# Edge weights kept in PSUM and two scaled vectors written to PSUM by ScalarE, in the second message passing of a graph network

## What was changed

The product of the two factors is written back to the `pws` bank, and the later products with it are formed there, in place. ScalarE no longer scales the three vector components in `scaled` but in `factor`, after its copy of `pwf`: the first goes to SBUF, the other two to the columns 128 to 383 of the `pwf` bank that it has just copied. VectorE takes them from there. The `pws` and `pwf` banks are free for TensorE only when the message is done. The same numbers are computed with the same count of instructions.

```diff
-        xs, xd = s.sb("xs", [P, 2, D]), s.sb("xd", [P, 2, 3 * P])
-        dot, x0w = s.sb("dot", [P, 2, P]), s.sb("x0w", [P, 2, P])
+        xs, xd = s.sb("xs", [P, 2, D]), s.sb("xd", [P, 2, P])
+        dot = s.sb("dot", [P, 2, P])
...
                 def message(b, k):
...
-                    ws, msgs = w[:, par, :], msg[:, par, :]
+                    ws, msgs = pws[par][:], msg[:, par, :]
...
                     vec.wait_ge(s_xs, t + 1)
-                    st.did(vec.tensor_tensor(dot[:, par, :], xd[:, par, 0:P], xd[:, par, P:2 * P], ALU.add))
                     vec.wait_ge(s_wf, t + 1)
-                    vec.tensor_tensor(ws, pws[par][:], ws, ALU.mult).then_inc(s_w2, 1)
+                    vec.tensor_tensor(ws, ws, w[:, par, :], ALU.mult).then_inc(s_w2, 1)
+                    vec.wait_ge(s_xd, t + 1)
+                    st.did(vec.tensor_tensor(dot[:, par, :], xd[:, par, :], pwf[par][:, P:2 * P], ALU.add))
+                    vec.wait_ge(s_w2, t + 1)
                     st.wait()
-                    st.did(vec.tensor_tensor(dot[:, par, :], dot[:, par, :], xd[:, par, 2 * P:3 * P], ALU.add))
-                    vec.wait_ge(s_w2, t + 1)
+                    st.did(vec.tensor_tensor(dot[:, par, :], dot[:, par, :], pwf[par][:, 2 * P:3 * P], ALU.add))
                     need(vec, s_seg, t - 1)
-                    st.did(vec.tensor_tensor(x0w[:, par, :], x0, ws[:, P:2 * P], ALU.mult))
                     st.did(vec.tensor_tensor(three(msgs[:, P:D]), three(xs[:, par, P:D]),
                                              ws[:, 2 * P:3 * P].unsqueeze(1).broadcast_to([P, 3, P]), ALU.mult))
+                    st.did(vec.tensor_tensor(ws[:, P:2 * P], x0, ws[:, P:2 * P], ALU.mult))
                     st.did(vec.tensor_tensor(msgs[:, 0:P], xs[:, par, 0:P], ws[:, 0:P], ALU.mult))
                     vec.wait_ge(s_st, DV * t + 2)
-                    st.did(vec.tensor_tensor(dot[:, par, :], dot[:, par, :], ws[:, 3 * P:D], ALU.mult))
+                    st.did(vec.tensor_tensor(ws[:, 3 * P:D], dot[:, par, :], ws[:, 3 * P:D], ALU.mult))
                     vec.wait_ge(s_st, DV * t + 4)
                     for c in range(3):
                         m = msgs[:, P * (c + 1):P * (c + 2)]
-                        vec.scalar_tensor_tensor(m, x0w[:, par, :], sh[:, t, 1 + c:2 + c], m, ALU.mult, ALU.add)
+                        vec.scalar_tensor_tensor(m, ws[:, P:2 * P], sh[:, t, 1 + c:2 + c], m, ALU.mult, ALU.add)
                     st.wait()
-                    vec.tensor_tensor(msgs[:, 0:P], msgs[:, 0:P], dot[:, par, :], ALU.add).then_inc(s_msg, 1)
+                    vec.tensor_tensor(msgs[:, 0:P], msgs[:, 0:P], ws[:, 3 * P:D], ALU.add).then_inc(s_msg, 1)
...
                 def scaled(b, k):
...
-                    act.activation(xs[:, par, :], srow[:, (EU * b + k) % S, 3 * P:SW], ACT.Copy, scale=sh[:, t, 0:1])
-                    for c in range(3):
-                        ins = act.activation(xd[:, par, P * c:P * (c + 1)], srow[:, (EU * b + k) % S, P * (4 + c):P * (5 + c)], ACT.Copy,
-                                             scale=sh[:, t, 1 + c:2 + c])
-                    ins.then_inc(s_xs, 1)
+                    act.activation(xs[:, par, :], srow[:, (EU * b + k) % S, 3 * P:SW], ACT.Copy, scale=sh[:, t, 0:1]).then_inc(s_xs, 1)
...
                 def factor(b, k):
...
                     act.activation(w[:, par, :], pwf[par][:], ACT.Copy).then_inc(s_wf, 1)
+                    act.wait_ge(s_wf, t + 1)
+                    for c in range(3):
+                        ins = act.activation(pwf[par][:, P * c:P * (c + 1)] if c else xd[:, par, :], srow[:, (EU * b + k) % S, P * (4 + c):P * (5 + c)], ACT.Copy,
+                                             scale=sh[:, t, 1 + c:2 + c])
+                    ins.then_inc(s_xd, 1)
...
                 def weights(b, k):
...
-                    need(pe, s_w2, t - 1)
+                    need(pe, s_msg, t - 1)
```

More of the change, by code:

```diff
@@ L1924, in edges1 @@
         s_add = [s.sem(f"added{k}") for k in range(R)]
-        s_prod, s_ip, s_ipT, s_h, s_soft, s_hid, s_wm, s_wf, s_w2, s_xs, s_st, s_same, s_msg, s_seg, s_row = (s.sem(n) for n in (
-            "pair_products", "inner", "innerT", "hidden_sums", "soft_steps", "hidden", "weight_products", "factors", "edge_weights", "scaled",
+        s_prod, s_ip, s_ipT, s_h, s_soft, s_hid, s_wm, s_wf, s_w2, s_xs, s_xd, s_st, s_same, s_msg, s_seg, s_row = (s.sem(n) for n in (
+            "pair_products", "inner", "innerT", "hidden_sums", "soft_steps", "hidden", "weight_products", "factors", "edge_weights", "scaled", "scaled_vectors",
             "steps", "same", "messages", "sums", "rows"))
```

## The computation

```python
edge_dst, edge_src = (edge_index[0], edge_index[1])
...
w = ssp(edge_attr @ W_f1) @ W_f2 * (ssp(s0 @ W_s1) @ W_s2)
w1, w2, w3, w4 = jnp.split(w, 4, axis=-1)
x0e, x1e = split_irreps(x[edge_src])
sh0, sh1 = (edge_sh[:, 0], edge_sh[:, 1:4])
out0 = w1 * x0e * sh0[:, None] + w4 * (jnp.einsum('eum,em->eu', x1e, sh1) / jnp.sqrt(3.0))
out1 = w2[:, :, None] * x0e[:, :, None] * sh1[:, None, :] + w3[:, :, None] * x1e * sh0[:, None, None]
edge_feat = merge_irreps(out0, out1)
out = jax.ops.segment_sum(edge_feat, edge_dst, num_segments=old_x.shape[0])
```

## The kernel as it stood

| | |
|---|---|
| measured time, median of 3 | 5198.11 us (5186.95 to 5206.11) |
| profiled execution | 5193.99 us, span 5191.9 us |
| granted TensorE clock, mean | 0.931 |
| busy over the span | PE 86%, DVE 72%, POOL 59%, ACT 40% |
| first gather of the stage issued | 2900.74 us |

### Its profile

How to read it: one execution, slowest core, us unless ns; L and a number is a source line. 1 busy time by engine, 2 the same in 40 slices (tenths; PEclk the granted TensorE clock), 3 DMA queues, 4 the chain that set the end, 5 groups by cost and what they waited for, 6 DMA issues and landing times. The chain is left out here.

```text
span 5191.9 us, 61416 instructions
## 1 busy us (share of the span) xinstructions
PE 4466.3 (86%) x16601; PEld 2321.9 (45%) x16601; DVE 3724.5 (72%) x9358; ACT 2083.7 (40%) x4527; POOL 3082.0 (59%) x2739
## 2 busy tenths in 40 slices
PE   6887887888868888895987699999999999999967
PEld 3334552222234444453655344444444555455543
DVE  6621227888888888774865488888888888888874
ACT  1111112222223333111325466666666666666630
POOL 0665655666656666400332488888888888888810
PEclk9998998888889999996998799999999999999988
DMA  4223115666656666305656788898898888888864
GB/s 150 70 73 113 37 37 164 179 182 177 179 146 181 180 181 182 83 25 212 191 175 231 229 215 211 207 212 213 210 207 213 206 209 200 206 204 205 204 153 140
DMA packets 361844, 881.31 MB, mean 170 GB/s; under 512 B 67295, under 2 KB 119502, under 8 KB 361257
## 3 DMA queue, kind: packets, MB, share of 16 engines
q0 software_dynamic: 216464, 662.10, 51.1%
q1 hardware_dynamic: 132639, 188.67, 11.2%
q10 hardware_dynamic: 12426, 26.88, 1.4%
HBM read 663.42 MB, written 214.45 MB: 169 GB/s over the span
## 5 line engine op out<-in xcount | busy, mean ns | idle before, releaser
L2016 POOL DMA_INDIRECT mid_acc<-m_out,m_il x416 | 739.9, 1779 | 142.0 <-issue 112.8
L956 PE MATMUL m_pm<-m_vrow,m_same 128*128 128x512 f32 x880 | 519.3, 676 | 122.3 <-DVE m_vrow L897 88.0
L2006 POOL DMA_INDIRECT m_drow<-mid_drow,m_ig x416 | 471.2, 1133 | 250.9 <-issue 116.7
L427 POOL DMA_INDIRECT mid_slots<-sort_rec,f_row x416 | 408.6, 982 | 326.5 <-PE f_acc L614 147.2
L805 PE MATMUL s_pq<-queries_q,s_same 128*128 x880 | 495.2, 694 | 103.6 <-ACT s_same L775 37.2
L730 POOL DMA_INDIRECT s_krow<-mid_att_rows,s_ix x440 | 416.3, 946 | 251.5 <-issue 119.5
L881 POOL DMA_INDIRECT m_vrow<-mid_att_rows,m_ix x440 | 418.6, 951 | 229.5 <-PE m_pm L957 131.2
L2006 POOL DMA_INDIRECT m_srow<-mid_srow,m_ig x416 | 447.6, 1076 | 126.8 <-issue 121.6
L2406 PE MATMUL m_pm<-m_msg,m_same 128*128 128x512 f32 x832 | 471.6, 649 | 54.3 <-DVE m_msg L2100 21.2
L2398 PE MATMUL m_pws<-m_w,m_hid 32*128 32x512 f32 x832 | 466.1, 640 | 27.8 <-DVE m_hid L2063 16.1
L2399 PE MATMUL m_pwf<-m_w,m_hid 32*128 32x512 f32 x832 | 468.9, 643 | 0.0
(11 more groups left out here) (384 smaller groups left out, 8686.7 us busy)
## 6 DMA issues: line engine op xcount, KB each, us to landing
mid_att_rows<-f_rows SPq DMA_DIRECT2D x75, 256.0 KB
mid_ys<-e_y SPq DMA_DIRECT2D x57, 256.0 KB
e_line<-in_src_lines POOLq DMA_DIRECT2D x52, 256.0 KB
m_line<-in_src_lines SPq DMA_DIRECT2D x104, 128.0 KB
m_xT<-mid_xhT SPq DMA_DIRECT2D x100, 128.0 KB
g_a<-mid_acc SPq DMA_DIRECT2D x50, 256.0 KB, 3.7
keep_w<-in_w SPq DMA_DIRECT2D x16, 512.0 KB
s_krow<-mid_att_rows,s_ix POOLq DMA_INDIRECT x440
```

The costliest lines, as they stand in the source:

```text
L427: pool.indirect_dma_start(io["slots"], bass.IndirectOffsetOnAxis(ap=sort.row[:, e:e + 1], axis=0), sort.rec[:, e, :], None,).then_inc(s_pu ...
L956: pe.matmul(pm[k % 4][:, 0:D], mine, vrow[:, k % SS, :], start=True, stop=True)
L2006: pool.indirect_dma_start(row, None, table, bass.IndirectOffsetOnAxis(ap=ig[:, n, t:t + 1], axis=0),).then_inc(s_g[t % S], 16)
L2016: pool.indirect_dma_start(io["acc1"][k % NACC], bass.IndirectOffsetOnAxis(ap=il[:, t:t + 1], axis=0), out[:, k % R, :], None, compute_op=A ...
```

## On the chip

Slower: a run takes 1.3% more time than it did.

The changed kernel takes 5273.52 us (median of 7 runs, 5263.25 to 5274.82) against 5203.57 us (8 runs): a ratio of 1.0132, 95% interval 1.0118 to 1.0146, about 70 us slower.

What follows compares the result with a forecast made beforehand. The prediction took GpSimd to set the stage's pace, about 4.9 us per tile, with TensorE right behind it. It added 0.04 us a tile, 17 us, for TensorE's new wait and came to 5215 us, range 5140 to 5290.

Steps and rivals of the forecast that it cites:

- TensorE's wait for the finished message: Weights of tile k+1 need message k-1 finished, not only its factor product; estimated 0.2 us more idle a tile.
- within half a per cent: Predicted outcome for the whole kernel's time, chance 0.42, against 0.20 for faster and 0.38 for slower.
- the spare time of TensorE: TensorE's idle 17 us in 400, 0.21 us a tile, absorbs most new waiting; only 0.04 us a tile added.
- strongest way to a clear loss: TensorE's weights meet an unfinished message in one tile of four, losing 1.28 us: 133 us, less half, near 5265 us.
- the surplus of 0.31 us a tile: GpSimd's gathers exceed those of the first message passing; put down to transfers, so none of a possible 128 us taken off.
- the three ScalarE copies behind the factor: Moving ScalarE's three copies behind the copy of the factor leaves them off the pace; no cost added.
- the additions behind the product: One more wait between the two additions in VectorE's message, 0.1 us a tile, within VectorE's idle 62 us of 400.

## Looking back

### Why the prediction was right in its direction and too small in its size

**The main cause is TensorE's wait for the finished message.** The prediction forecast a small loss, 5215 us with a range of 5140 to 5290, and named this wait as what costs; 5273.52 us lies in the range, but the loss was forecast as 17 us (5198.11 to 5215) and measured as about 70, and the outcome that it held most likely, within half a per cent, did not come. Changing only that wait in the kernel before gave a ratio of 1.0109 (1.0074 to 1.0143), and the whole change 1.0132 (1.0118 to 1.0146). With the edge weights back in SBUF, so that TensorE may go on after the second addition of the message, the loss was gone (0.9979). Keeping the weights in PSUM with ScalarE's copies back at their old place was as slow as the change (1.0139). The `pws` bank holds the weights until the last step of the message, so with two banks TensorE can't run ahead of VectorE.

**The step that failed: the spare time of TensorE.** The prediction estimated 0.2 us more idle a tile and let all but 0.04 us of it vanish in the 0.21 us that TensorE was idle already. In the half of the stage with keys and values the idle time grew nearly in full, from 0.21 to 0.38 us a tile. From 3000 to 3900 us TensorE's idle time ahead of the sums stayed (24.6 us before, 23.0 after), and that ahead of the weight products rose from 15.0 to 43.3 us, of which 28.9 us for the message: 28.9 us over 174.7 tiles are 0.17 us a tile, just the growth. The old idle pieces were waits of their own, for the hidden layer and for the copy of the sums, and they took in none of the new one. In the half with queries the step held better: there the old idle time was mostly a wait of the sums for the message (13.1 us from 4100 to 4800 us), the new wait for the message (25.6 us, 0.18 us a tile) took its place, and the idle time grew by only 0.05 us a tile, from 0.16 to 0.21.

**A term that was missing: the clock.** In the half with keys and values TensorE's granted clock was 0.98 before and 0.95 after, and its busy time per tile rose from 4.625 to 4.773 us for the same matmuls. That is 0.15 of the 0.31 us lost a tile, about as much as the idle time itself. The wait brings it: with only that wait changed the clock of this half was 0.96, and in the two other kernels without that wait, with only the order changed and with the edge weights back in SBUF, 0.98. After one gap of 1.42 us, for the message, the clock stood at 0.73, 0.50 and 0.92 in windows of 2 us, though TensorE was busy all through them. But only 9 of the 24 places where it fell lie behind such a gap; the other 15 lie behind the shorter gaps that the kernel before has too, where it fell 9 times. Why it fell there more often is open. In the half with queries the clock was 1.00 before and after, in spite of 31 waits of up to 1.0 us. The prediction counted a stall at its own length only.

**Where luck came in.** As its strongest way to a clear loss the prediction priced a meeting with an unfinished message in one tile of four, at 1.28 us, less half for TensorE's spare time: 66 us, near 5265 us, which is close to what was measured. The sizes were others. From 3000 to 4800 us the weight products waited for a message 58 times in 353 tiles, one in six, for 1.03 us on average (59.9 us), and the slower clock, which that sum does not have, added about 0.15 us a tile over some 200 tiles, 30 us.

**A wrong reading: what made GpSimd slow.** The prediction saw that the gathers took 1133 and 1076 ns where those of the first message passing took 951, put the surplus of 0.31 us a tile down to the DMA transfers, and took nothing off for it. In the changed kernel 0.20 us of it went away, and 0.13 us of each scatter. What went came from VectorE's products with two operands in SBUF. At nearly the same pace and with the same wait of TensorE, the scatter took 1801 ns with the weights in SBUF and 1645 with them in PSUM, the gathers 1153 and 1118 against 1042 and 1022, 0.36 us a tile together; and a gather that began beside the 128x384 product with the edge weights took 1434 ns on average in the kernel before, 969 with the weights in PSUM, and 961 beside an idle VectorE. The Trainium skill, in the page "SBUF — State Buffer", section "Who interferes with whom", has a rule of which this would be a case: a VectorE instruction with two SBUF inputs contends with a GpSimd instruction that reads SBUF, as its second input comes through the interface that both share. The direction of these runs agrees. The gathers of the first message passing were a poor yardstick: 419 of 440 began beside VectorE's addition of sums, which has one operand in PSUM, and took 945 ns, and the 8 that began beside its product with two SBUF inputs alone took 1236.

**Why that relief did not shorten the kernel.** In the changed kernel the scatter and two gathers take 1647 + 1026 + 985 ns = 3.66 us a tile, 0.33 less than the 3.99 of before, or 137 us over 416 tiles. GpSimd had set the pace; now it waits 137 us for TensorE's hidden layer and 84 us for messages between 3000 and 4800 us. TensorE stood right behind it, busy 860 of 900 us, so there was at most about 4% to win, and the wait took more than that away. In the half with keys and values the tile took 5.09 us both with the wait alone and with the wait and the weights in PSUM, so there the relief was worth nothing. In the half with queries these two took 5.16 and 5.08 us, and the two kernels without that wait 4.91 and 4.88. Why the changed kernel lost only 0.03 us a tile there (5.02 against 4.99) is open, as it was not run beside these four. What the relief would bring without the wait wasn't tried: it needs a third bank for each factor beside the eight banks that the stage's PSUM tiles hold already.

**Right:** the three ScalarE copies behind the factor, and the additions behind the product, are off the pace. That order alone gave 0.9982 (0.9966 to 0.9998).

### What to carry to other kernels

Computing in place in a PSUM bank saves operands in SBUF but holds the bank until the last reader, so look first at which matmul takes that bank next and when its engine wants to issue it. When an engine is busy 95% of the time, its remaining idle time is a reserve for a new wait only where the new wait takes the place of an old one for the same thing; ask what each idle piece waits for. New gaps of TensorE can also lower its clock: here that cost as much as the gaps in one half of the stage (0.15 and 0.17 us a tile), and nothing in the other.

### What was not expected of the hardware

- GpSimd's indirect DMA instructions depend on where VectorE's operands lie: a scatter 1801 ns and gathers 1153 and 1118 ns beside products in SBUF, 1645, 1042 and 1022 ns beside the same products in PSUM, at nearly the same number of tiles.
- One idle stretch of TensorE of 1.42 us was followed by windows at a granted clock of 0.73 and 0.50, although the engine was busy for the whole of them. The same two gaps of 0.65 and 0.70 us, 1.8 us apart, stand in the kernel before in two places: at 3512 us the clock stayed at 1.00 behind them, at 3550 us it fell to 0.80 and 0.50.
- VectorE's products cost nearly the same with operands in PSUM: the 128x512 product of the factors took 681 ns written to SBUF and 691 ns written back to PSUM, the 128x128 steps with two tensor inputs 278 to 283 ns in the kernel before and 274 to 289 ns in the changed one.
